# The second product of a grouped mixture: one group of 128 result columns instead of two, and the copy out on ScalarE

## The edit

In the second product the 256-column matmul is split into two of 128 columns, high by high and high by low, which accumulate together with low by high in the same 128 columns of PSUM. So each tile and half has three matmuls of 128 columns instead of one of 256 and one of 128. The results of a round are 256 adjacent columns; ScalarE copies them out where VectorE reduced 512 to 256. Other lines only change which semaphores are shared and the counts that their waits start from.

```diff
                     for f in range(2):
                         cols = tile(2 * t + f)
                         at_ = bass.ds(o + (2 * FF + f * C), C)
-                        mm(ps[:, m_ % 2, t * 2 * P:(t + 1) * 2 * P], hid_hi[:, m_ % 4, cols], w2[:, :, at_],
+                        mm(ps[:, m_ % 2, tile(t)], hid_hi[:, m_ % 4, cols], w2[:, 0, at_],
                            start=(t == 0 and f == 0), stop=False, skip_group_check=True)
-                        m = mm(ps[:, m_ % 2, t * 2 * P:t * 2 * P + P], hid_lo[:, m_ % 4, cols], w2[:, 0, at_],
+                        mm(ps[:, m_ % 2, tile(t)], hid_hi[:, m_ % 4, cols], w2[:, 1, at_],
+                           start=False, stop=False, skip_group_check=True)
+                        m = mm(ps[:, m_ % 2, tile(t)], hid_lo[:, m_ % 4, cols], w2[:, 0, at_],
                                start=False, stop=(t == n - 1 and f == 1), skip_group_check=True)
                 m.then_inc(s["y_mm"], 1)
...
+            def results_out(m_):
+                n = min(2, TILES - 2 * m_)
+                act.wait_ge(s["y_mm"], DONE["y_mm"] + m_ + 1)
+                if m_ >= 4:
+                    act.wait_ge(y_stored[m_ % 4], 16 + 16 * (m_ // 4))
+                a(ys[:, m_ % 4, 0:n * P], ps[:, m_ % 2, 0:n * P], ACT.Copy).then_inc(s["y_ready"], 1)
+
             high_gathered(0)
             for j in range(TILES):
                 swish2(j)
                 if j % 2 and j >= 3:
                     high_hidden((j - 3) // 2)
+                if j % 2 == 0 and j >= 6:
+                    results_out((j - 6) // 2)
                 if j % 4 == 2 and j // 4 + 1 < GROUPS4:
                     high_gathered(j // 4 + 1)
             high_hidden(ROUNDS - 2)
+            results_out(ROUNDS - 3)
             high_hidden(ROUNDS - 1)
+            results_out(ROUNDS - 2)
+            results_out(ROUNDS - 1)
             nc.scalar.preload_act_table_set("natural_log_exp_and_others")
...
-            def results_out(m_):
-                n = min(2, TILES - 2 * m_)
-                dve.wait_ge(s["y_mm"], DONE["y_mm"] + m_ + 1)
-                if m_ >= 4:
-                    dve.wait_ge(y_stored[m_ % 4], 16 + 16 * (m_ // 4))
-                v.tensor_reduce(ys[:, m_ % 4, 0:n * P].rearrange("p (t c) -> p t c", t=n),
-                                ps[:, m_ % 2, 0:n * 2 * P].rearrange("p (t l c) -> p t c l", t=n, l=2),
-                                AX.X, ALU.add).then_inc(s["y_ready"], 1)
-
             low_gathered(0)
             for j in range(TILES):
                 multiply2(j)
...
-                if j % 2 == 0 and j >= 6:
-                    results_out((j - 6) // 2)
             low_hidden(ROUNDS - 2)
-            results_out(ROUNDS - 3)
             low_hidden(ROUNDS - 1)
-            results_out(ROUNDS - 2)
-            results_out(ROUNDS - 1)
```

More of the change, by code:

```diff
@@ L90 @@
 w2_split
-w_high w_split x_high x_split ce_T ceT_ready weight gate up silu scaled hid hid_high hid_split down t2_ready
+w_high w_split x_high x_split ce_T ceT_ready weight gate up silu hid hid_high hid_split down t2_ready
 bq4_ready pick_ready
-k3_mm q3_mm v3_mm v3_ready q3_exp_in q3_exp k3_neg k3_exp k3_ready kcum q3_divisor q3_ln q3_factor q3_ready q3T q3T_ready k3T k3T_ready ctx ctx_ready
-q3a_ready q3b_ready v3exp_ready s3 s3_masked o3T o3T_ready proj3 tbo_ready t3_ready fin_ready""".split()
+k3_mm q3_mm v3_mm v3_ready k3_ready q3_factor q3_ready q3T q3T_ready k3T k3T_ready
+q3a_ready q3b_ready v3exp_ready s3_masked o3T o3T_ready tbo_ready fin_ready""".split()
 LATER = {
@@ L99 @@
     "starts_ready": ("neg_max", 4), "rows_ready": ("attn_norm", 4), "offsets_ready": ("x1_ready", 4), "xg_split": ("s_mask", 2),
-    "hidden": ("h1_ready", 2), "hl_ready": ("cm2_ready", 2), "y_ready": ("h2_ready", 2), "w2_high": ("f_ready", 2),
+    "hidden": ("h1_ready", 2), "hl_ready": ("cm2_ready", 2), "y_ready": ("ca_z", 2), "w2_high": ("f_ready", 2),
     "xg_high": ("hT_ready", 2), "gated": ("attn_T_ready", 4), "hh_ready": ("expd", 8), "out_stored": ("xh_stored", 32),
[3 rows of a table added]
+    "scaled": ("ca_hs", 2),
 }
@@ L877, in _ @@
             pe.wait_ge(s["k3T_ready"], 1)
-            pe.wait_ge(s["ctx_ready"], 1)
+            pe.wait_ge(s["ctx_ready"], DONE["ctx_ready"] + 1)
             causal_scores(0)
@@ L881, in _ @@
                 if i == 1:
-                    pe.wait_ge(s["q3_exp_in"], 2)
+                    pe.wait_ge(s["q3_exp_in"], DONE["q3_exp_in"] + 2)
                     running_keys(1, 2)
@@ L897, in _ @@
             project_out(2, 7)
-            pe.wait_ge(s["t3_ready"], 1)
+            pe.wait_ge(s["t3_ready"], DONE["t3_ready"] + 1)
             residual(0)
@@ L902, in _ @@
             gate_up(0, 0, 0, weigh=False)
-            pe.wait_ge(s["t3_ready"], 3)
+            pe.wait_ge(s["t3_ready"], DONE["t3_ready"] + 3)
             turn_combine(0, 7, 1)
@@ L1194, in keys_in @@
                 a(k3m[:, t4, :], tiled(ps[:, 3, :], 4), ACT.Relu, scale=-1.0).then_inc(s["k3_neg"], 1)
-                act.wait_ge(s["k3_neg"], hf + 1)
+                act.wait_ge(s["k3_neg"], DONE["k3_neg"] + hf + 1)
                 a(k3m[:, t4, :], k3m[:, t4, :], ACT.Exp, scale=-1.0).then_inc(s["k3_exp"], 1)
@@ L1199, in query_weights @@
                 t4 = slice(4 * hf, 4 * hf + 4)
-                act.wait_ge(s["q3_exp_in"], hf + 1)
+                act.wait_ge(s["q3_exp_in"], DONE["q3_exp_in"] + hf + 1)
                 a(q3[:, t4, :], q3p[:, t4, :], ACT.Exp).then_inc(s["q3_exp"], 1)
@@ L1207, in expand_queries @@
                 if i >= 2:
-                    act.wait_ge(s["s3"], 2 * i - 2)
+                    act.wait_ge(s["s3"], DONE["s3"] + 2 * i - 2)
                 for hd in range(4, H3):
@@ L1215, in query_factor @@
                 t4 = slice(4 * hf, 4 * hf + 4)
-                act.wait_ge(s["q3_divisor"], hf + 1)
+                act.wait_ge(s["q3_divisor"], DONE["q3_divisor"] + hf + 1)
                 a(k3m[:, t4, :], k3m[:, t4, :], ACT.Ln).then_inc(s["q3_ln"], 1)
-                act.wait_ge(s["q3_ln"], hf + 1)
+                act.wait_ge(s["q3_ln"], DONE["q3_ln"] + hf + 1)
                 a(k3m[:, t4, :], k3m[:, t4, :], ACT.Exp, scale=-1.0).then_inc(s["q3_factor"], 1)
@@ L1958, in moe_turn @@
                     v.tensor_tensor(sil3[:, u, :], ps[:, 6 + k % 2, :], sil3[:, u, :], ALU.mult).then_inc(s["scaled"], 1)
-                    dve.wait_ge(s["scaled"], step + 1)
+                    dve.wait_ge(s["scaled"], DONE["scaled"] + step + 1)
                     dve.wait_ge(s["up"], step + 1)
@@ L1982, in key_features @@
                 t4 = slice(4 * hf, 4 * hf + 4)
-                dve.wait_ge(s["k3_exp"], hf + 1)
+                dve.wait_ge(s["k3_exp"], DONE["k3_exp"] + hf + 1)
                 v.scalar_tensor_tensor(k3[:, t4, :], tiled(ps[:, 3, :], 4), 0.0, k3m[:, t4, :], ALU.max, ALU.add)\
@@ L1988, in query_sums @@
                 t4 = slice(4 * hf, 4 * hf + 4)
-                dve.wait_ge(s["q3_exp"], hf + 1)
+                dve.wait_ge(s["q3_exp"], DONE["q3_exp"] + hf + 1)
                 link(v.tensor_reduce(h8[:, 1, t4, :], heads(q3[:, t4, :]), AX.X, ALU.add))
@@ L1994, in query_divisor @@
                 t4 = slice(4 * hf, 4 * hf + 4)
-                dve.wait_ge(s["kcum"], hf + 1)
+                dve.wait_ge(s["kcum"], DONE["kcum"] + hf + 1)
                 v.scalar_tensor_tensor(heads(k3m[:, t4, :]), heads(tiled(ps[:, bank, :], 4)), 1e-6,
@@ L2004, in context @@
             def context(hf, bank):
-                dve.wait_ge(s["ctx"], hf + 1)
+                dve.wait_ge(s["ctx"], DONE["ctx"] + hf + 1)
                 v.tensor_tensor(ctx3[:, 2 * hf:2 * hf + 2, :], tiled(ps[:, bank, 0:2 * C], 2),
@@ L2014, in mask_scores @@
                     n = 2 * i + j
-                    dve.wait_ge(s["s3"], n + 1)
+                    dve.wait_ge(s["s3"], DONE["s3"] + n + 1)
                     v.tensor_tensor(s3[:, i % 2, 4 * j:4 * j + 4, :],
@@ L2024, in residual3 @@
                 dve.wait_ge(s["tbo_ready"], tiles[0] // 4 + 1)
-                dve.wait_ge(s["proj3"], part_ + 1)
+                dve.wait_ge(s["proj3"], DONE["proj3"] + part_ + 1)
                 v.tensor_tensor(t3[:, ts, :], t3[:, ts, :], tiled(ps[:, bank, cols], len(tiles)), ALU.add)\
                     .then_inc(s["t3_ready"], 1)
-                dve.wait_ge(s["t3_ready"], part_ + 1)
+                dve.wait_ge(s["t3_ready"], DONE["t3_ready"] + part_ + 1)
                 half_spread(tiles[0] // 4, t3, tiles, tiles[-1] % 4 == 3)
@@ L2036, in expand_queries @@
                 if i >= 2:
-                    dve.wait_ge(s["s3"], 2 * i - 3)
+                    dve.wait_ge(s["s3"], DONE["s3"] + 2 * i - 3)
                 v.tensor_tensor(q3x[:, i % 2, 0:4, :],
```

## The program it belongs to

```python
top_vals, top_idx = jax.lax.top_k(router_logits, TOP_K)          # E=16, TOP_K=2
weights = jax.nn.softmax(top_vals.astype(jnp.float32), axis=-1)
...
def step(acc, ew):
    wg, wu, wd, ce = ew                                          # H=128, F=256
    hid = jax.nn.silu(x @ wg) * (x @ wu)
    y = hid @ wd
    return (acc + ce[:, None] * y, None)
```

## The kernel as it stood

| | before |
|---|---|
| times of three runs | 387.67, 388.96, 432.76 us |
| the profiled execution's own time | 389.09 us |
| its span in the trace | 387.0 us |
| TensorE (PE) busy | 329.5 us, 85% |
| VectorE (DVE) busy | 243.1 us, 63% |
| ScalarE (ACT) busy | 178.9 us, 46% |
| GpSimd (POOL) busy | 168.4 us, 44% |
| PE busy, 195 to 205 us and 205 to 215 us | 9.97 and 10.00 us |
| DVE, ACT busy, 205 to 215 us | 8.22, 5.12 us |
| PE granted clock, 175 to 185, 185 to 195, 195 to 205 us | 0.78, 0.87, 1.00 |
| the second product's matmuls, first and last start | 177.5 and 226.2 us |

### Its profile

The page is one execution under the profiler, slowest core; times in us unless marked ns, Lnnn a source line. Parts: engine busy times, 40 slices in busy tenths (PEclk is TensorE's granted clock), DMA queues, the critical chain, the costliest instruction groups (busy, mean ns, idle before and its releaser), DMA issues.

```text
span 387.0 us, 5446 instructions
## 1 busy us (share of the span) xinstructions
PE 329.5 (85%) x1703; PEld 233.2 (60%) x1703; DVE 243.1 (63%) x602; ACT 178.9 (46%) x438; POOL 168.4 (44%) x168
## 2 busy tenths in 40 slices
PE   6999898899999767664999990278999888999995
PEld 2553255577777632253888850266877765877773
DVE  3567676557667898413587830575766798666652
ACT  1443435866777553012445420136761555665452
POOL 9600003994000070488762017740351254896653
PEclk9999989999999957658899996578999999999999
DMA  7000014030000800011347144200000400000000
GB/s 225 1 2 1 1 38 166 0 124 0 3 1 29 325 30 0 21 41 27 77 82 76 50 111 161 54 0 0 2 1 3 163 2 0 0 3 0 1 29 27
DMA packets 10587, 18.14 MB, mean 47 GB/s; under 512 B 1232, under 2 KB 6224, under 8 KB 10432
## 3 DMA queue, kind: packets, MB, share of 16 engines
q1 hardware_dynamic: 9056, 14.71, 11.3%
q0 software_dynamic: 1504, 3.08, 4.8%
HBM read 14.71 MB, written 3.08 MB: 46 GB/s over the span
## 4 chain that ended last, share of the span: by engine, by line
PE 60%; DVE 19%; POOL 7%; ACT 5%; issue 4%; DMA 3%; POOLq 0%; SPq 0%; DVEq 0%; ACTq 0%
PE ps L554 5%; PE ps L843 4%; PE ps L832 4%; PE ps L527 3%; PE ps L653 3%; PE ps L544 3%; PE ps L655 3%; PE ps L654 3%; POOL area_s L1409 3%; PE ps L778 2%; PE ps L754 2%; POOL w L1341 2%; POOL area L1418 2%; PE ps L756 2%; PE ps L755 2%
## 5 line engine op out<-in xcount | busy, mean ns | idle before, releaser
L1375 POOL TENSOR_TENSOR hid_lo<-area_s,hid_hi 128x512 fp32r<-128x512 f32 x32 | 41.4, 1294 | 28.0 <-ACT hid_hi L1175 28.0
L1341 POOL TENSOR_TENSOR w<-w_raw,w 128x768 fp32r<-128x768 f32 x16 | 29.0, 1819 | 46.8 <-ACT w L1036 46.1
L365 PE MATMUL ps<-warm,ones_bf 128*128 128x512 bf16 x134 | 42.0, 467 | 1.5 <-POOL warm L1299 1.5
L1409 POOL DMA_INDIRECT area_s<-x_rows,rows_i x31 | 29.6, 956 | 26.2 <-DVE rows_i L1842 14.9
L1958 DVE TENSOR_TENSOR area_s<-ps,area_s 128x512 f32<-128x512 f32 x32 | 22.1, 690 | 20.4 <-ACT area_s L1168 18.8
L653 PE MATMUL ps<-x_hi,w_hi 128*128 128x512 f32 x64 | 28.5, 445 | 3.4 <-DVE area_s L1963 3.4
L1168 ACT ACTIVATE area_s<-ps 128x512 f32<-128x512 f32 x32 | 19.1, 597 | 22.7 <-PE ps L655 22.6
L1654 DVE TENSOR_REDUCE m<-ps 128x2 f32<-128x512 f32 x24 | 16.6, 692 | 18.2 <-PE ps L527 18.1
L365 PEld LDWEIGHTS ps<-warm,ones_bf 128*128 128x128 bf16 x134 | 14.9, 118 | 20.7 <-issue 12.1
L1142 ACT ACTIVATE area_s<-ps 128x256 f32<-128x256 f32 x31 | 11.9, 385 | 33.3 <-PE ps L756 33.1
L1418 POOL DMA_INDIRECT area<-y_rows,slot_i x16 | 15.1, 946 | 27.5 <-DMA y_rows<-area_s 23.0
(11 more groups left out here) (319 smaller groups left out, 860.7 us busy)
## 6 DMA issues: line engine op xcount, KB each, us to landing
w_raw<-experts_in SPq DMA_DIRECT2D x4, 1536.0 KB, 6.6
w_raw<-experts_in SPq DMA_DIRECT2D x1, 1920.0 KB, 7.4
y_rows<-area_s SPq DMA_DIRECT2D x15, 128.0 KB, 2.1
pack<-pack_in SPq DMA_DIRECT2D x1, 1370.5 KB, 8.6
w_raw<-experts_in SPq DMA_DIRECT2D x1, 1152.0 KB, 5.4
x<-x_in SPq DMA_DIRECT2D x2, 256.0 KB, 3.0
x_rows<-xh SPq DMA_DIRECT2D x2, 256.0 KB, 2.0
out<-x SPq DMA_DIRECT2D x2, 256.0 KB, 3.0
```

The source lines that it names most:

```text
L365: mm(ps[:, bank, :], ones_bf[:, :], warm[:, :], start=True, stop=True)
L1341: g.tensor_tensor(w2_rest[:, e, cols], w2_words[:, e, cols], w2_first[:, e, cols].bitcast(F32), ALU.subtract)\
L1375: g.tensor_tensor(hid_lo[:, u, :], hid3[:, u, :], hid_hi[:, u, :].bitcast(F32), ALU.subtract).then_inc(s["hid_split"], 1)
L1409: g.indirect_dma_start(out=xg[:, j % GATHERS, :], out_offset=None, in_=x_rows, in_offset=bass.IndirectOffsetOnAxis(ap=rows_i[:, j:j + 1], ...
```

## Measured

The edit cost 1.4% of the run time.

| | before | changed |
|---|---|---|
| median | 389.49 us | 396.91 us |
| ratio to the time before | | 1.0141, 95% interval 1.0093 to 1.019 |
| profiled execution's own time, span | 389.09, 387.0 us | 436.57, 434.5 us |

The ratio stands for 5.5 us more on 389.49 (3.6 to 7.4).

The account below looks back on a forecast made before the run. The prediction took TensorE to bound the grouped mixture: 388.96 + 6.2 (third matmuls) - 0.6 (stretched entries) - 0.5 (tail) = 394.1 us. It forecast 394.0 us, range 390.5 to 397.5, with chance 0.82 of staying within 2%.

Parts of the forecast that it names:

- TensorE sets the end of this stage: Grouped mixture, 183 to 223 us: the chain of waits is TensorE alone, with VectorE and ScalarE only in its last 4 us.
- A matmul costs about 0.115 us however few its columns: Second product, float32 weights: three matmuls of 128 columns cost 0.345 us where the pair costs 0.23, 0.115 us more per pair.
- eight of 32 columns in 1.06 us: Matmuls of float32 weights with only 32 columns: eight take 1.06 us, about 0.12 us each, the sign for a fixed cost.
- 54 groups lie on the chain: Second product: of 62 pairs, 8 fall where GpSimd splits and gathers set the pace, so 54 count.
- the 6.2 predicted: Second product: time added by the third matmul over the 54 pairs that count, 6.2 us longer.
- What the change gives back, 1.1 us: Grouped mixture: savings of 0.6 us from stretched entries and 0.5 us in the tail.
- 0.6 us to stretched first matmuls: Within the stage: stretched entries (0.49 us where 0.23 is normal) sum to about 1.2 us; half comes back, 0.6 us.
- 0.5 us to VectorE's reductions leaving the tail: Tail of the stage: VectorE's reductions stand between the last products; an estimated 0.5 us is saved there.
- The copy on ScalarE is free within the stage: Per round VectorE loses a 0.68 us reduction, ScalarE gains a copy of about 0.385 us; neither is the limit there.
- The rival that three short matmuls take 0.23 us like the pair: Second product: short matmuls overlap weight loads better, only the savings are left, 387.5 us; no chance of its own.
- The one on the far side: Second product: slices at register addresses stretch every third matrix beyond 0.115 us, towards 398 us; no chance of its own.

## Afterwards

### Why the prediction was right, and where its steps were off

The main cause of the slower time is the load of four-byte weights that each matmul brings with it (the weights are the stationary matrix, here the hidden activations). A matmul with 128 by 128 float32 weights holds TensorE for about 0.112 us, at 64 columns as at 128. A group, the matmuls of one tile and one half of the contraction, took 0.23 us as a pair of 256 and 128 columns and takes 0.335 us as three of 128. The stage runs from the last long wait for a gather to the last store of results, and 58 groups run in it: 58 times 0.105 is 6.1 us more of TensorE time, where the chain of waits stays on TensorE nearly throughout (before: 52 of the 58 groups are in it). The kernel took 5.5 us longer (3.6 to 7.4), its stage 4.98 us (44.10 to 49.08).

Three measurements show the cause. With each of the three matmuls cut to 64 columns the group stayed at 0.335 us and the kernel at 1.0114 times the time before, like the changed kernel's 1.0141. With the split alone, into the old column groups and with VectorE reducing as before, the group took 0.33 us and the kernel 394.01 and 395.88 us, against 391.10 before. With two-byte weights the recorded load fell from 191 to 100 ns and the distance between matmuls from 0.112 to 0.057 us.

A smaller cause is the copy on ScalarE. The chain of waits over the middle of the stage, 16 tiles with 32 groups, at a granted clock of 1.00 in every kernel, one trace of each:

| us | whole | second product's matmuls | first matmuls of the 16 tiles |
|---|---|---|---|
| before | 24.57 | 6.98 | 4.81 |
| copy on ScalarE alone | 25.67 | 6.96 | 5.69 |
| split alone | 27.14 | 10.24 | 4.06 |
| both, the changed kernel | 28.17 | 10.24 | 5.07 |
| both, with constants for the weights' addresses in registers | 26.98 | 10.28 | 3.92 |

The split adds 3.3 us of matmuls and takes 0.75 us off the first matmuls of tiles. The copy adds about 1 us, with the old pair (24.57 to 25.67) and with three matmuls (27.14 to 28.17), nearly all of it in those first matmuls.

The Trainium skill, page "TensorE: Matmul & The Clock Gate", section "LDWEIGHTS (loading the stationary operand)", gives the time of a load as its columns divided by 1.2, in ns; for 128 columns that is an estimate of 107 ns. The trace's distance of 0.112 us between matmuls is near it. Its section "Weight-path perf modes" says that the compiler turns the fast weight load on for 128 weights of a type other than FP32, and that it was measured about twice as fast; the recorded 191 ns with four-byte weights and 100 ns with bf16 agree with it. Its section "Back-to-back issue gap" gives about 81 ns for a matmul of 128 columns in a stream of loads and matmuls; here it was 112 ns with four-byte weights and 57 ns with bf16, and the measurement decides.

Point by point:

- **TensorE sets the end of this stage: right.** It stays full after the change (10.00 us busy in each window of 10), while VectorE fell from 8.22 to about 5 us in 10 with nothing gained in the middle of the stage.
- **A matmul costs about 0.115 us however few its columns, inferred from eight of 32 columns in 1.06 us: right in kind.** It measured 0.112 us at 64 and 128 columns, so a group cost 0.105 us more and not 0.115. The row itself was a loose ground: 1.06 us by eight is 0.13, and its end is modelled.
- **54 groups lie on the chain: four short.** From the last wait for a gather on, 58 groups run, since only one round had run before. All 58 are in the changed kernel's chain; the chain before holds 52, as it passes through VectorE's work at the end. The errors of the two factors cancel by luck: 6.1 us against the 6.2 predicted.
- **What the change gives back, 1.1 us: the size is luck, both terms were wrong.** Against 6.1 us of added matmuls the stage is 4.98 us longer, which leaves 1.1 us. The prediction gave 0.6 us to stretched first matmuls that VectorE's relief would shorten. They grew, from 4.81 to 5.07 us in the middle of the stage, and that part gave nothing back: 32 times 0.105 is 3.4 us, and it became 3.60 us longer. It gave 0.5 us to VectorE's reductions leaving the tail. The last 18 groups of the stage did give back 0.8 us (1.9 us added, 1.12 longer), but as much with the split alone and the reductions still on VectorE (12.46 us in both, 11.34 before). The remaining 0.6 us is in the first 8 groups, where the clock was granted at 0.74 before and 0.82 after, and shows nothing of the change.
- **Where the stretched first matmuls come from: not in the prediction.** The first matmul of a tile was sometimes stretched from 0.23 to 0.49 us. TensorE's queue reads the address of that tile's weights into registers ahead of it (0.30 and 0.15 us for the two main steps); with constants in place of all such addresses the 0.49 us entries are gone from the middle of the stage. With the split alone they are nearly gone as well (4.06 us for sixteen). That the longer stream of matmuls hides more of the register work is a reading; no run varied the length alone.
- **The copy on ScalarE is free within the stage: not so.** It costs about 1 us in the middle, as the table shows. With the copy alone and the old matmuls the last 18 groups took 0.5 us less, and the kernel took 1.0013 times the time before (0.998 to 1.0046), so the whole time doesn't show the loss. With constant addresses the copy stretched nothing (3.92 us), so it acts together with the register work; how was not isolated.
- **The rival that three short matmuls take 0.23 us like the pair: refuted** by the 0.335 us. The one on the far side, that addresses in registers stretch every third matmul, is refuted too: it was 0.11 us with register addresses and with constant ones.

### What to carry to other kernels

With four-byte weights a matmul of 64 or 128 columns cost its weight load here, 0.112 us, and one of 256 hardly more (0.23 us for it and one of 128): join short matmuls that share weights into one wide one, and let an engine off the chain of waits add the column groups. Before moving work off an engine, look whether the chain passes through it, and what the engine that takes the work over does for the one that sets the pace: VectorE was 82% busy in a window of 10 us and its relief gave nothing back in the middle of the stage, while the copy on ScalarE cost about 1 us there. And where TensorE's work between two reads of a register address gets shorter, expect the reads to show.

### What the runs showed of the hardware that was not expected

- Halving the time of the three matmuls with bf16 operands (0.335 to 0.17 us a group, 58 groups, 9.6 us less work) left the kernel where it was: 1.0126 against 1.0141 times the time before. Only with all register work for addresses gone as well did it fall to 0.9917.
- One read of an address for TensorE takes about 0.30 us for the load and 0.15 us for the arithmetic on it, per tile, and there are smaller steps of 42 to 69 ns for single matmuls. With four-byte matmuls, taking all of them out shortened the middle of the stage by 1.2 us (28.17 to 26.98); with the bf16 ones the whole stage went from 49.40 (184.36 to 233.76 us) to 41.82 us. Reads and smaller steps were not told apart.
- The same register work left the first matmuls of sixteen tiles at 4.06 us with the results taken out by VectorE, and at 5.07 us with the copies on ScalarE.
- In the chain the old pair shows as steps of 0.17 and 0.06 us, which reads as if the 128-column matmul were the cheap one:

```profile
206.31 0.06 PE ps L780
206.37 0.17 PE ps L778
```

  The three equal matmuls show 0.11 each, and so do those of 64 columns. So single steps of unequal matmuls in this stream are not each one's cost, and only the sum of a group is read as one here.
